# First value weights through SyncE's queue as f32, turned into bf16 by GpSimd, with value groups one tile behind

## What was changed

SyncE sends the first half of the value weights, as f32, in four parts behind three x tiles, into the part of `R1` that is used later for the rotary products. GpSimd copies them to `Z` in eight pieces of 512 columns, each with its signal, and the first value group waits for one piece per matmul. The gate weights are asked for right behind the identity. `LAG_V` goes from 2 to 1, and SyncE no longer waits for the fourth x tile before it asks for the fifth.

```diff
-LAG_V = 2
+LAG_V = 1
...
+    wvf = R1[:, 4096:8192]
...
+    s_wf = [sem("wf%d" % i) for i in range(4)]
+    s_wc = sem("wc")
...
             if tt == 0:
-                t.wait_ge(s_wv[half], 16 * (s + 1))
+                if g > 0:
+                    t.wait_ge(s_wv[half], 16 * (s + half))
                 if half == 1:
                     t.wait_ge(s_ve, g)
             bank = P[4 + tt % 2]
             for fc in range(NFC):
+                if g == 0:
+                    t.wait_ge(s_wc, fc + 1)
                 mm = t.matmul(bank[:, 0:512], xnT[:, fc * L + tt * 128: fc * L + (tt + 1) * 128],
...
         g.dma_start(out=idb[:, :], in_=idn_d).then_inc(s_id, 16)
-        g.wait_ge(s_x[1], 16)
-        load_v(0)
         g.dma_start(out=gws[:, :], in_=gw_d).then_inc(s_gw, 16)
+        for fc in range(NFC):
+            if fc % 2 == 0:
+                g.wait_ge(s_wf[fc // 2], 16)
+            g.tensor_copy(Z[:, fc * 512:(fc + 1) * 512], wvf[:, fc * 512:(fc + 1) * 512]).then_inc(s_wc, 1)
...
         for tt in range(NT):
             x_load(0, tt)
-            if tt == NFIRST - 1:
-
-                y.wait_ge(s_x[tt], 16)
+            if tt == 2:
+
+                for i in range(4):
+                    y.dma_start(out=wvf[:, i * 1024:(i + 1) * 1024],
+                                in_=wv_d[0, :, i * 1024:(i + 1) * 1024]).then_inc(s_wf[i], 16)
```

## The program it belongs to

```python
xn = _layernorm(x, axis=-1)
x = x + attn(xn, Wq, bq, Wk, bk, Wv, bv, Wo, bo, scale) + ffn(xn, gate_w, gate_b, expert_w, expert_b)

# attn, per sequence
q, k, v = xn @ Wq.T + bq, xn @ Wk.T + bk, xn @ Wv.T + bv     # 16 heads of 64
q, k = apply_rope(q) * scale, apply_rope(k)
o = softmax(where(i < j, -100000.0, q @ k.T)) @ v
attn = o @ Wo.T + bo

# ffn
weights = softmax(xn @ gate_w + gate_b); weights = where(weights >= 0.1, weights, 0); weights /= sum(weights)
out = sum(weights[:, e] * (xn @ expert_w[e] + expert_b[e]) for e in range(8))
```

## Baseline

| | |
|---|---|
| median of 3 executions | 1814.36 us (1812.86 to 1973.94) |
| profiled execution: time | 1823.24 us |
| profiled execution: span of the slowest core | 1821.7 us |
| spans of the eight cores | 1802.2 to 1821.7 us |
| TensorE busy | 1751.6 us, 96% |
| VectorE busy | 827.6 us, 45% |
| ScalarE busy | 908.1 us, 50% |
| GpSimd busy | 189.8 us, 10% |
| DMA | 150.44 MB, mean 83 GB/s |

### One profiled run, no edit

How to read it: one execution, slowest core, us unless ns; L and a number is a source line. 1 busy time by engine, 2 the same in 40 slices (tenths; PEclk the granted TensorE clock), 3 DMA queues, 4 the chain that set the end, 5 groups by cost and what they waited for, 6 DMA issues and landing times.

```text
span 1821.7 us, 39438 instructions; the slowest of 8 cores (1802.2 to 1821.7 us)
## 1 busy us (share of the span) xinstructions
PE 1751.6 (96%) x14492; PEld 806.6 (44%) x14578; DVE 827.6 (45%) x1477; ACT 908.1 (50%) x1554; POOL 189.8 (10%) x186
## 2 busy tenths in 40 slices
PE   4999999999999999999999999999999998999999
PEld 2444444444444444445444344444444444444444
DVE  5677434444344334643216773334333343344443
ACT  4422487777877781004311335787777876700000
POOL 0366200000000000000005660000000000000000
PEclk9999999999999999999999999999999999999999
DMA  9545502121226425253624544122111264152133
GB/s 255 94 91 116 162 6 47 34 48 37 49 48 164 94 49 133 42 93 79 176 109 96 109 94 127 26 37 37 25 37 37 49 132 92 34 141 47 25 97 134
DMA packets 105015, 150.44 MB, mean 83 GB/s; under 512 B 58880, under 2 KB 59136, under 8 KB 98176
## 3 DMA queue, kind: packets, MB, share of 16 engines
q1 hardware_dynamic: 97056, 97.18, 19.3%
q0 software_dynamic: 7776, 50.74, 16.6%
HBM read 156.07 MB, written 25.30 MB: 100 GB/s over the span
## 4 chain that ended last, share of the span: by engine, by line
PE 87%; issue 4%; DVE 3%; DMA 2%; SPq 1%; POOL 1%; ACT 1%; another core or an unknown queue 0%; DVEq 0%; POOLq 0%; ACTq 0%
PE P L383 31%; PE P L363 23%; PE P L476 9%; PE P L412 6%; PE P L432 6%; PE P L315 6%; PE P L440 3%; DVE s_R L617 2%; DMA s_kT<-s_R 1%; SPq L1071 1%; DMA s_gws<-gw 1%; PE P L358 1%; PE P L338 1%; PE P L300 1%; DVE s_st L556 0%
## 5 line engine op out<-in xcount | busy, mean ns | idle before, releaser
L918 ACT ACTIVATE s_Z<-P,s_negm 128x512 bf16<-128x512 f32 (+3 forms) x1280 | 698.6, 625 | 207.4 <-PE P L412 202.7
L617 DVE SCALAR_TENSOR_TENSOR s_R<-P,s_wcol,s_R 128x512 f32<-128x512 f32 x512 | 369.4, 748 | 562.0 <-PE P L383 380.7
L383 PE MATMUL P<-s_w,s_xnT 64*128 64x512 bf16 x5120 | 611.3, 378 | 13.0 <-DVE s_R L617 12.3
L383 PEld LDWEIGHTS P<-s_w,s_xnT 64*128 64x128 bf16 x5120 | 264.3, 94 | 273.7 <-issue 61.0
L363 PE MATMUL P<-s_w,s_xnT 128*128 128x512 bf16 x1504 | 332.3, 379 | 4.0 <-DVE s_R L617 2.4
L476 PE MATMUL P<-s_xnT,s_w 128*128 128x512 bf16 x1002 | 225.0, 379 | 6.1 <-DVE s_R L728 3.6
L363 PEld LDWEIGHTS P<-s_w,s_xnT 128*128 128x128 bf16 x1536 | 149.3, 98 | 183.1 <-issue 6.1
L412 PE MATMUL P<-s_qo,s_kT 64*128 64x512 bf16 (+3 forms) x1280 | 201.7, 347 | 6.8 <-ACT s_Z L918 3.0
L432 PE MATMUL P<-s_Z,s_vh 128*32 128x512 bf16 (+3 forms) x2560 | 180.0, 351 | 4.5 <-issue 4.5
L939 POOL DMA_DIRECT2D s_w<-wex x36 | 19.2, 533 | 1329.9 <-PE P L383 981.5
L476 PEld LDWEIGHTS P<-s_xnT,s_w 128*128 128x128 bf16 x1024 | 97.4, 98 | 131.7 <-issue 19.1
(11 more groups left out here) (92 smaller groups left out, 829.9 us busy)
## 6 DMA issues: line engine op xcount, KB each, us to landing
s_w<-wex POOLq DMA_DIRECT2D x36, 1024.0 KB, 9.4
s_R<-x SPq DMA_DIRECT2D x64, 256.0 KB, 5.1
s_kT<-x SPq DMA_DIRECT2D x16, 512.0 KB, 5.7
s_w<-wqk POOLq DMA_DIRECT2D x8, 1024.0 KB, 10.7
s_kT<-s_R SPq DMA_DIRECT2D x128, 64.0 KB, 2.0
s_qo<-s_R SPq DMA_DIRECT2D x128, 64.0 KB, 2.1
s_XS<-rec SPq DMA_DIRECT2D x32, 256.0 KB, 4.2
part<-s_R SPq DMA_DIRECT2D x32, 256.0 KB, 4.2
```

Of the source, the lines that this page charges most:

```text
L383: return t.matmul(P[tt % 2][:, 0:512], xnT[lo:lo + 64, fc * L + tt * 128: fc * L + (tt + 1) * 128], W[ld % 2][lo:lo + 64, fc * 512:(fc + 1 ...
L617: v.scalar_tensor_tensor(a, bank[:, 0:512], wcol[:, tt * 8 + e: tt * 8 + e + 1], a, op0=ALU.mult, op1=ALU.add).then_inc(s_ac, 1)
L918: a = sc.activation(pt(m, kp, h)[:, off:512], P[2 + kp * 2 + h][:, off:512], AF.Exp, bias=negm[:, c:c + 1])
```

## Timing with the edit

New time over old: 1.0046, so close to no change.

Slower, and not faster: 1821.62 us median against 1813.01 us (21 executions of each). The ratio of the two is 1.0046, with a 95% interval of 1.0038 to 1.0054, which is 8.3 us. Executions in which one die's cores (0 to 3, or 4 to 7) were held at a lower clock are left out of every ratio and every mean here; one profile, that of the kernel before with seven waits, has such a die, cores 0 to 3, and its rows are shown from the other. The profiled execution of after took 1816.53 us with spans of 1805.6 to 1815.0 us. The profiled one of before, with 1823.24 us, is one of the longest of its kind and that of after one of the shortest, so the two spans can't be compared; stretches can.

What follows compares the result with a forecast made beforehand. The prediction took TensorE to bound the kernel behind a 72 us lead-in where it waits; -6.0 + 3.3 - 1.9 + 1.5 = -3.1 us turned 1814.36 us into 1811 us, range 1805 to 1818 us.

Steps and rivals of the forecast that it cites:

- The first value group ends 6.0 us sooner: Lead-in on TensorE: value weights on SyncE's queue let this group end near 20.6 instead of 26.7 us.
- the first quarter of the weights: Lead-in on SyncE's queue: behind three x tiles, this part was to land near 10 us, the last near 16 us.
- the 1.27 us taken from an addition of two operands: Lead-in on GpSimd: bound for each of eight 512-column copies, 10.1 us together, done near 20.3 us.
- 2.1 MB ahead of the fourth x tile starve the statistics: Lead-in rival: rounds stretch by 1 us each and the kernel is slower, 1817 us; no chance of its own given.
- VectorE's copy of the values comes one iteration earlier, and about one tile, 3.3 us, goes back.: Lead-in on VectorE: with values one tile behind, the next tile's statistics wait for the copy, +3.3 us.
- A round stretches by 0.3 us, five rounds long: 1.5 us.: Lead-in's two-tile loop through VectorE, ScalarE and TensorE: a value group waits for the spread and its signal, +1.5 us.
- One value group fewer behind the last transposes returns 1.9 us.: End of the lead-in on TensorE: one value group less before the projections, -1.9 us.
- The rest of the kernel is TensorE's and keeps the gain.: Everything behind the lead-in: bound by TensorE, so the 3.1 us gained ahead of the projections stay.

## Afterwards

### Why the prediction was wrong

The prediction was 1811 us, 0.2% faster; the kernel became 0.46% slower, 1821.6 against 1813.0 us. Two causes add up, and each was shown by a kernel with it alone or without it. The main one is the length of TensorE's instruction stream: the change puts eight waits for GpSimd's copies where one stood, seven instructions more. With nothing but seven idle waits put into the kernel before, the time rose by 0.40% (0.27 to 0.54%), and with one wait in place of the change's eight its loss fell from 0.48% to 0.17%. The smaller cause is the lead-in, the stretch up to the first projection of queries and keys, and there mostly that the value groups run one tile behind the transposes and not two.

**The first value group ends 6.0 us sooner, and this was counted as saved time.** The 6.0 us came, but the step from them to the time is the first that failed. The group ended near 20.4 instead of 26.7 us. The parts were off in ways that cancelled: the first quarter of the weights landed at 13.9 us and not 10 us, and GpSimd's copies took 0.6 us each and not the 1.27 us taken from an addition of two operands. But hardly anything of it was left when the fifth tile's transposes began, at 30.39 us against 30.87 us before. VectorE takes the tiles in order, and its iteration for the fourth tile began when that tile landed behind the weights, at 19.76 us; the fifth followed at 22.86 us, where before it had begun at 22.96 us. With the weights sent the new way and the values two tiles behind as before, the projections even began 0.8 us later than before: alone, the early group was worth nothing. With the weights sent behind the fourth tile instead, the fifth waited, until 22.15 us. The prediction had this as its rival ("2.1 MB ahead of the fourth x tile starve the statistics") and took it for a matter of longer rounds.

**VectorE's copy of the values comes one iteration earlier, and about one tile, 3.3 us, goes back.** Set against 6.0 us that weren't on the path, this term couldn't give what it promised. What the one-tile lag costs was measured whole: put alone into the kernel before, it made the projections begin 5.0 us later.

**A round stretches by 0.3 us, five rounds long: 1.5 us.** The mechanism was right, the term mis-sized: a round of two tiles, in which the value group now waits for ScalarE's copy of the transposed tile, took 7.02 instead of 6.57 us, 2.3 us in five rounds.

**One value group fewer behind the last transposes returns 1.9 us.** Right: from the end of the last transposes to the projections it took 3.8 us instead of 5.8 us. But a low clock took most of it back, of which the sum had no term. TensorE ran ahead, idled 3.3 us, and its granted clock fell from 2.4 to 1.2 GHz; in the profile of the kernel after the groups at 31.3 and 53.6 us took 3.14 and 2.92 us instead of 1.89 us. With filler matmuls in the gaps no core fell, and the lead-in was 1.2 us shorter. In sum the lead-in became 3.4 us longer instead of 3.1 us shorter. What this costs in the whole kernel is read from the change with one wait in place of eight: a core's span was 3.0 us longer in the mean.

**"The rest of the kernel is TensorE's and keeps the gain."** This is the step that failed with the most weight. The rest isn't indifferent to what is put ahead of it. Three pairs of kernels that differ by the seven waits lie 6.0, 6.6 and 8.8 us apart in the mean span of a core (in two of them the first value group also begins at another time, which left the lead-in the same within 0.3 us). The traces show by which way. TensorE's instructions come in blocks of 256, 16 KB by DMA, about every 10 us; where such a packet is late, behind expert weights in the same DMA engines, TensorE stops in the middle of its work. 137 long stops in ten profiles lie at one position of the stream modulo 256, and they ended in the median 1.45 us after such a packet had landed. Seven instructions more move where in the work those places lie, through both sequences, and here they moved them to worse ones: kernels whose stream had 31901 instructions stopped there for 2.6 to 4.9 us a core in their profiles (stops of over half a us), those with 31908 for 7.3 to 8.6 us, but for the profile of the kernel after itself with 3.3 us, which was an unusually short execution. The new way of the weights is cleared, and with it the earlier gate weights and the wait that SyncE dropped: with values two tiles behind and one wait the time was 0.9999 (0.9987 to 1.0011) of the kernel before's.

What stays open: that the seven instructions cost the time is shown, that they do it through the late packets is read from traces and wasn't tested by moving the packets. Nor is all of it accounted for. Over 76 of the 80 cores in the ten profiles, a core's span without its lead-in grows by 1.3 us for each us of these stops; an estimate from this and the stops above gives 3.6 to 4.7 us of the 6.0 to 8.8 us (the lower with the profile of the kernel after, the higher without it). Why these seven make it worse and not better is open too. The block's end comes three matmuls earlier, some 0.7 us, and in the pair of profiles compared the stop was 2.0 us longer, so a part of it is the packet's own lateness. The kernel with fillers, shifted by another 74, stopped on all eight cores near 610 us (3 to 7.5 us) and hardly at 1263 and 1500 us. No kernel was run to find a good shift.

### What to carry to other kernels

Before a gain at the start is counted, follow each engine's fixed order to the transfer that ends last, and not only to the one that is removed: bytes taken off one queue and put into another stand ahead of something. In a long unrolled kernel, an instruction added to the busiest engine's stream moves the ends of all later blocks; when a small change costs more than its stretch shows, pad the old kernel with the same number of idle instructions and time that. Where one semaphore wait does what eight would, take the one, and compare variants at equal stream length.

### What was not expected of the hardware

- TensorE waits for its own instructions: stops of 1.5 to 7.5 us at position 187 or 188 modulo 256 of its stream, each ended 0.8 to 3.5 us after a 16 KB instruction packet landed. Once it ran, such a packet took about 1 us in the median; it was its start that was late, in most cases some 20 us behind the one before instead of 10.
- Seven more instructions in TensorE's stream, waits for a semaphore already reached, made a kernel, 1807 us long in the mean of its cores, 6.0 us longer.
- The clock can make a stop dearer: behind the 4.63 us stop at 1498.8 us of the kernel before with seven waits eight matmuls took 0.94 us instead of 0.61 us. Its mean granted clock was 0.9977 against 0.9991.
- GpSimd turned 128 x 512 f32 into bf16 in 0.6 us, while its addition of two f32 operands of that size takes 1.27 us.
